# Statistics groups read as four contiguous pieces with 4 KB rows

## The diff under test

The input is viewed as four contiguous quarters of 512 KB a group, and in a quarter partition p holds 4 KB that follow those of partition p-1. Every group is issued as four transfers, each into its quarter of the buffer's columns; for the first 125 groups all four count on the group's semaphore, and TensorE waits for 64 instead of 16 a group. Which values of a group lie on which partition changes; sums and maxima run over all of them.

```diff
-    x_group = x.rearrange("b (n c) h w -> (b n) (c h w)", c=GC).rearrange("n (p f) -> n p f", p=128)
+    x_quarter = x.rearrange("b (n c) h w -> (b n) (c h w)", c=GC).rearrange("n (k p f) -> n k p f", k=4, p=128)
...
             for n in range(NT):
                 if n >= NGS:
                     sp.wait_ge(largest_square_done, n - NGS + 1)
-                if n >= QT:
-                    for h in range(4):
-                        sp.dma_start(gslot(n % NGS)[:, quarter(h)], x_group[n][:, quarter(h)]).then_inc(
-                            last_quarter_landed[4 * (n - QT) + h], 16)
-                    continue
-                sp.dma_start(gslot(n % NGS), x_group[n]).then_inc(group_landed[n % NGS], 16)
+                for h in range(4):
+                    landed = group_landed[n % NGS] if n < QT else last_quarter_landed[4 * (n - QT) + h]
+                    sp.dma_start(gslot(n % NGS)[:, quarter(h)], x_quarter[n, h]).then_inc(landed, 16)
...
                 if n < QT:
-                    pe.wait_ge(group_landed[n % NGS], (n // NGS + 1) * 16)
+                    pe.wait_ge(group_landed[n % NGS], (n // NGS + 1) * 64)
```

## The program it belongs to

```python
def _gn(v, G=16, eps=1e-5):
    g = v.reshape(B_, G, C_ // G, H_, W_)
    m = jnp.mean(g, axis=(2, 3, 4), keepdims=True)
    s = jnp.var(g, axis=(2, 3, 4), keepdims=True)
    return ((g - m) / jnp.sqrt(s + eps)).reshape(v.shape)

# layer 0: 3x3 convolution, input and weights quantised with ONE scale, the largest |value| of the whole tensor
s = jnp.max(jnp.abs(t)); q = jnp.clip(jnp.round(t * (127.0 / s)), -127.0, 127.0)
x = x + _L0_conv_ref(_gn(x), L0_conv_weight, L0_conv_bias)
# layer 1: 2-d FFT, 32 x 16 modes mixed over the channels, inverse FFT
x = x + _L1_conv_ref(_gn(x), L1_conv_R_real, L1_conv_R_imag)
```

## The kernel as it stood

| | |
|---|---|
| time, median of 3 runs | 1175.51 us (1171.99 to 1176.53) |
| the profiled execution, slowest core | span 1167.3 us (cores: 1155.6 to 1167.3 us) |
| busy share of the span | PE 64%, DVE 71%, ACT 65%, POOL 6% |
| DMA | 379.69 MB in 35486 packets, mean 325 GB/s |
| read from memory, written | 326.35 MB, 52.43 MB |
| transfers of 2 MB groups | 98 into the ring and 27 into the area, 42.3 and 42.4 us from issue to landing |

### Profiler output for the unedited kernel

How to read it: one execution, slowest core, us unless ns; L and a number is a source line. 1 busy time by engine, 2 the same in 40 slices (tenths; PEclk the granted TensorE clock), 3 DMA queues, 4 the chain that set the end, 5 groups by cost and what they waited for, 6 DMA issues and landing times.

```text
span 1167.3 us, 14280 instructions; the slowest of 8 cores (1155.6 to 1167.3 us)
## 1 busy us (share of the span) xinstructions
PE 744.9 (64%) x6058; PEld 277.3 (24%) x6058; DVE 829.8 (71%) x487; ACT 753.2 (65%) x834; POOL 68.5 (6%) x52
## 2 busy tenths in 40 slices
PE   3565665565666656666666666664699999767600
PEld 0111111111111111111111111111356666631100
DVE  1767697677776777777777677779999997469900
ACT  3777777777777777777777777777688887300000
POOL 3000000000000000000000000000343440000000
PEclk8657656656565566556656566667899999987755
DMA  9999999999999999999999999999899981899999
GB/s 293 339 343 340 341 346 341 341 340 339 340 344 341 339 343 343 345 342 347 340 344 345 344 345 343 340 330 339 294 310 322 334 267 37 266 304 335 348 352 323
DMA packets 35486, 379.69 MB, mean 325 GB/s; under 512 B 4256, under 2 KB 4576, under 8 KB 6496
## 3 DMA queue, kind: packets, MB, share of 16 engines
q1 hardware_dynamic: 30240, 345.09, 87.3%
q10 hardware_dynamic: 4608, 33.56, 8.0%
q0 software_dynamic: 576, 0.15, 0.1%
HBM read 326.35 MB, written 52.43 MB: 324 GB/s over the span
## 4 chain that ended last, share of the span: by engine, by line
DMA 57%; PE 21%; DVE 10%; ACT 6%; issue 1%; SPq 1%; DVEq 0%
DMA ring<-in_x 52%; PE ps L896 7%; DVE x L560 5%; ACT ring L412 5%; PE ps L843 4%; PE ps L916 3%; DMA out<-ring 3%; PE ps L932 3%; DVE ring L818 2%; DMA ring<-x_scratch 1%; ACT ps L398 1%; PE ps L1045 1%; PE ps L865 1%; DVE ring L702 1%; DVE x L628 0%
## 5 line engine op out<-in xcount | busy, mean ns | idle before, releaser
L560 DVE TENSOR_REDUCE x<-ring 128x1 f32<-128x4096 f32 x98 | 432.9, 4420 | 186.1 <-ACT ring L412 186.1
L843 PE MATMUL ps<-ring,spare 128*32 128x512 f32 x1600 | 338.5, 981 | 159.4 <-DMA ring<-in_x 159.2
L412 ACT ACTIVATE ring<-ring,x 128x4096 f32<-128x4096 f32 x98 | 363.4, 3709 | 3.2
L398 ACT ACTIVATE ps<-ps 128x512 f32<-128x512 f32 x128 | 74.4, 581 | 133.3 <-PE ps L843 133.2
L560 DVE TENSOR_REDUCE x<-area 128x1 f32<-128x4096 f32 x27 | 119.2, 4419 | 43.1 <-ACT area L412 43.0
L865 PE MATMUL ps<-spare 128*128 128x1 f32 x256 | 63.3, 316 | 111.6 <-ACT ps L398 111.6
L843 PEld LDWEIGHTS ps<-ring,spare 128*32 128x32 f32 x1600 | 65.5, 147 | 278.1 <-issue 250.1
L865 PEld LDWEIGHTS ps<-spare 128*128 128x128 f32 x256 | 52.3, 255 | 318.5 <-ACT ps L398 318.5
L843 PE MATMUL ps<-area,spare 128*32 128x512 f32 x448 | 91.8, 960 | 41.6 <-DMA area<-in_x 41.6
L896 PE MATMUL ps<-area,spare 128*64 128x512 bf16 x768 | 98.0, 392 | 9.2 <-DVE area L695 6.0
L412 ACT ACTIVATE area<-area,x 128x4096 f32<-128x4096 f32 x27 | 100.1, 3709 | 0.9
(11 more groups left out here) (161 smaller groups left out, 419.2 us busy)
## 6 DMA issues: line engine op xcount, KB each, us to landing
ring<-in_x SPq DMA_DIRECT2D x98, 2048.0 KB, 42.3
area<-in_x SPq DMA_DIRECT2D x27, 2048.0 KB, 42.4
ring<-in_xo SPq DMA_DIRECT2D x32, 1024.0 KB, 10.0
out<-ring ACTq DMA_DIRECT2D x23, 1024.0 KB, 32.6
x_scratch<-ring SPq DMA_DIRECT2D x18, 1024.0 KB, 12.5
ring<-x_scratch SPq DMA_DIRECT2D x9, 1024.0 KB, 17.1
area<-x_scratch SPq DMA_DIRECT2D x8, 1024.0 KB, 7.2
out<-area ACTq DMA_DIRECT2D x8, 1024.0 KB, 42.7
```

What stands on the lines that cost most here:

```text
L398: act.activation(bank(n % 3), bank(n % 3), ACT.Identity, accum_out=partial_sums[:, n:n + 1]).then_inc(group_partial_sums_done, 1)
L412: act.activation(gslot(n % NGS), gslot(n % NGS), ACT.Square, bias=st(1, n), accum_out=last_squares[:, 4 * (n - LT):4 * (n - LT) + 1] if n ...
L560: nc.vector.tensor_reduce(most, gslot(n % NGS), AXX, ALU.max).then_inc(largest_square_done, 1)
L843: last = mm(bank(n % 3)[32 * g:32 * g + 32, :], negm_s, gslot(n % NGS)[:, j * HW:(j + 1) * HW], start=(j < 4), stop=(j >= 4))
```

## Forecast, written ahead of the run

The prediction took the input reads to set the pace where the change acts, 785 us for 128 groups. It added 3 us for packets and completions to 1175.5 us, about 1179 us, with a range of 1155 to 1207 us.

## Timing with the edit

Change in run time: +1.7%.

The changed kernel took 1194.78 us (median of 4 runs, 1194.41 to 1195.73) against 1176.02 us before. The latter is the median of four runs, one of which, with 1198.19 us, fell into a slower state of the chip that the kernel does not decide; the three others lie between 1171.99 and 1176.53 us with a median of 1175.51 us. Against these the change costs 19.3 us; the ratio is 1.0173 with a 95% interval of 1.0152 to 1.0193.

The account below looks back on a forecast made before the run.

Parts of the forecast that it names:

- the 1153 us: Whole kernel: the strongest case for faster, 22 us off through quicker reads; faster by over 0.5% had chance 0.28.
- the reads set the pace of the stage: Statistics stage: input transfers hold 52% of the span; 6.13 us a group at 342 GB/s, VectorE 4.42, ScalarE 3.71.
- three more issues a group lie off the path: Input issue: three added issues a group cost nothing on the path while transfers are queued ahead.
- completions cost little: Input reads: four times the completion writes, counted with the packets in one small term of 3 us.
- packets and completions together cost 3 us: Input reads: 4 KB packets, four times as many, and their completions add 3 us, a small part of 26 us.
- 8 KB packets pass at 348 and 352 GB/s: Late in the kernel: two slices show 8 KB packets no slower than 16 KB ones, at 348 and 352 GB/s.
- idle engines lowered the 331 GB/s of 786 to 804 us: Mixed 4 and 8 KB rows, 786 to 804 us: DMA digits of 5 to 7 make 331 GB/s partly idleness.
- 26 us more: All groups: at 331 GB/s each would take 6.34 us, 26 us more in all.
- a limit shared by the cores hides the price of packets: Input reads: something the cores share may hold one core's transfers, and then packets cost little.
- contiguous pieces could reach 352 GB/s: Input reads: contiguous pieces let memory deliver the best slice's 352 GB/s, 5.96 us a group, 22 us off.

## Review

### Why the prediction had the right side and too small a size

The main cause is the number of packets. Cutting the reads of the statistics from 16 KB into 4 KB rows lowered the rate of that stage from 342 to 330 GB/s, and the time rose from 1175.5 to 1194.8 us.

The forecast was 1179 us. That is slower by 0.3%, and the prediction gave "slower by over 0.5%" the same chance as "within 0.5%", 0.36 each; so it leaned to the side that came out and did not choose it. The measured time lies within the range of 1155 to 1207 us, whose ends were not worked out: the lower one left out the 1153 us that the prediction itself named for faster reads.

- **That the reads set the pace of the stage: right.** The DMA share stayed at 1.00 from 400 to 800 us while the rate fell from 342 to 330 GB/s, the maxima and squares kept their 4.42 and 3.71 us, and the end of the statistics moved from 813.5 to 839.1 us, the mean of the cores in the two traces.
- **That three more issues a group lie off the path: right.** With the same 4 KB packets in one transfer a group the kernel took 1196.2 us, 1.0174 times the kernel before on its chip. The trace of the changed kernel shows issues of 1.3 us in the median, and the chain puts 54% of the span on them; that is SyncE held up while the DMA engines are busy all the time. A chain that names an issue line asks for the DMA share before it is believed.
- **That completions cost little: right.** That kernel with one transfer a group has 16 completions a group in place of 64, and reads at 331 GB/s, as the changed kernel does with 330.
- **That packets and completions together cost 3 us: the step that failed, a sixth of the 19.3 us measured.** Two kernels pin the term to the packet. Reads in the old order, with one transfer and one set of 16 completions a group, but written in pieces so that packets are 4 KB, ran at 331 GB/s and 1.0179 times the time before. Packets of 2 KB ran at 315 GB/s and 1.0489 times the time. Each further packet costs a DMA engine some 9 ns by the rates and 6 to 8 ns by the times.
- **The reason that 8 KB packets pass at 348 and 352 GB/s: a misreading.** These slices at the end of the kernel before hold mostly writes. In the one of 352 GB/s nothing is read at all (q10 is the queue of the output), in the one of 348 more than half of the bytes are written; they say nothing of the rate of reads:

```profile
DMA packets 1401, 10.21 MB, mean 352 GB/s; under 512 B 155, under 2 KB 155, under 8 KB 155
## 3 DMA queue, kind: packets, MB, share of 16 engines
q10 hardware_dynamic: 1401, 10.21, 101.2%
```

- **The reason that idle engines lowered the 331 GB/s of 786 to 804 us: a misreading too.** The DMA share of that window is 1.00. But that its "26 us more" comes near the 25.6 us between the two traces is in part luck: 438 of its 1013 data packets have 8 KB, the other cores read at 327 to 348 GB/s in the same window, and the medians differ by 19.3 us. A better place was there in the same trace: from 774 to 788 us nearly all data packets are the 4 KB ones of the last three groups, and the eight cores read at 326 to 336 GB/s. First the window of the prediction, core 0; then 774 to 788 us on core 2, as busy time and as packets:

```profile
786.00:804.00 18.00, 12.26 (x62) 2.61 (x54) 15.68 (x13) 16.48 (x28) 0.00 (x0) 0.86 1.00 331
...
774.00:788.00 14.00, 9.77 (x52) 3.36 (x50) 10.27 (x3) 10.44 (x14) 0.00 (x0) 0.58 1.00 332
...
DMA packets 1215, 4.65 MB, mean 332 GB/s; under 512 B 135, under 2 KB 135, under 8 KB 1197
```

- **That a limit shared by the cores hides the price of packets: not borne out.** All eight cores lost the same (342 or 343 to 330 or 331 GB/s). Whether the time of a packet passes in the DMA engine or on the way to the memory isn't settled: no run had part of the cores idle.
- **That contiguous pieces could reach 352 GB/s: they did not.** Contiguous quarters, quarters cut from 16 KB rows, and rows in their old order all read at 329 to 331 GB/s with 4 KB packets. In time, contiguous quarters were the better by about 6 us (1.0173 against 1.023 times the kernel before, both with four transfers a group), which repays no more than a part of the loss.
- **A shallower queue is not the cause.** The kernel before, held to five groups from issue to maximum, took 1178.7 us against 1174.3 us, with one hole of some microseconds near 140 us, and from 400 to 800 us read at 339 to 342 GB/s on the eight cores.

The Trainium skill, "DMA: Bandwidth & Descriptors", in "Why small descriptors are slow (HBM only)", states a fixed overhead of about 3 cycles a packet beside one cycle for 32 bytes. An estimate from that page: four packets of 128 + 3 cycles against one of 512 + 3 make 1.7% more. Its direction agrees with the traces; the measured rates, 342 against 330 GB/s, make 3.6%, and the measurement decides.

### What to carry to other kernels

When a stage is bound by DMA with a share of 1.00, the size of the packets is still a lever: count the packets per engine, and price them from a stretch of the same kernel that already uses the smaller rows, after a look at whether that stretch reads or writes and what else is mixed into it. Here contiguity in the memory was worth less than long rows: contiguous quarters were 6 us better than quarters cut from 16 KB rows, and still 19 us worse than whole 16 KB rows. And split a transfer by columns or by groups before ranges of partitions, if its rate matters: by columns the reads fell to 330 GB/s, by ranges of 32 partitions to 216.

### What the runs showed of the hardware

From 100 to 600 us, where the cores only read the input, all eight gave 342 to 343 GB/s with 16 KB packets, 329 to 331 with 4 KB, and 313 to 317 with 2 KB, always with a DMA share of 0.98 or more.

Four transfers of 32 partitions with 16 KB rows, in place of one of 128 partitions, ran at 216 GB/s and lengthened the kernel from 1174 to 1606 us, though the data packets and the bytes of a group were the same. The Trainium skill, "SBUF — State Buffer", in "Door 1: The DMA port swizzle", states that a transfer's bandwidth depends on how many of 16 ports its partitions reach, and that bits 2 to 4 and bit 6 of the partition number choose the port. By that rule 32 neighbouring partitions reach 8 of the 16, which by the page's 436 GB/s would be an estimated 218 GB/s; the trace, with 216 GB/s, agrees.
